# Late weight maxima, natively multiplied first units, a redealt last stage and a split output in an eight-core attention, MoE and quantised feed-forward kernel

## The chip, the cores and the metric

The kernel runs on the 8 cores of one Trainium2 chip. The metric is the device time in microseconds (us) of the slowest core; the cores exchange nothing. The engines are named as the profile names them: PE (TensorE matmuls and transposes, with PEld for its weight loads), DVE (VectorE), ACT (ScalarE), POOL (GpSimd) and SP (SyncE, which here only issues transfers).

## The reference

Four residual steps over x of shape (4, 256, 256), each on a layer-normed input (the helpers' setup is cut):

```python
def _L0_xattn_ref(x, k, v, Wh, wg_w, wo_w, gn_gamma, gn_beta):   # k = v = ctx
    Q, K, V = (einsum('bshd,hde->bshe', heads(t), Wh) for t in (x, k, v))
    masked = einsum('bshe,bthe->bhst', Q, K) / sqrt(hd) * Dn      # decay mask
    A = maximum(abs(masked.sum(axis=0)), 1.0)                     # sum over the batch
    O = einsum('hst,bthe->bshe', A, V).reshape(b, s, dim)
    Y = (O - mu) / sqrt(var + GN_EPS) * gn_gamma + gn_beta
    return relu(x @ wg_w) * Y @ wo_w

def _L0_ffn_ref(x, gate_w, w13, w2, sw13, sw2):                   # 16 experts, top 6
    combine = top-6 softmax shares of x @ gate_w.T
    out = sum over experts of combine[:, e] * (silu(g_e) * u_e @ w2_e.T)
    return out + swiglu(x, sw13, sw2)                             # 176 columns each

def _L1_xattn_ref(q, k, v, gamma):                                # 8 heads over the sequence axis
    sm = softmax(einsum('bhdq,bhdl->bhql', qh, kh) / sqrt(32))
    return gamma * einsum('bhql,bhdl->bhdq', sm, vh)

def _L1_ffn_ref(x, w_gate_up, w_down):                            # 1408x256 and 256x704
    # _ste(v): round(v / scale) * scale, scale = row maximum of |v| / 127
    gate, up = split(_ste(x) @ _ste(w_gate_up).T)
    return _ste(silu(gate) * up) @ _ste(w_down).T
```

## The kernel before

Each core owns 32 of the 256 positions of each of the 4 sequences, so 128 token rows of 256 columns, one row per partition. All weights are streamed to every core. The order of work on each engine is written out by hand, and semaphores link the engines; there is no scheduler. The stages are these.

**First attention.** PE forms Wh times its transpose, the scores against all 1024 context tokens (`L867`), the values (`L856`), the mask and fold (`L877`), the product with the values (`L889`). DVE does the group norm (`L520`, `L523`), POOL the gate times gamma and beta, and PE the projection. PE also runs matmuls on zeros (`L825`, the helper `warm`) between the steps.

**MoE in 18 units.** Two shared units and 16 experts of 176 hidden columns. For the unit `k`, the weights arrive as `up_raw`; ACT casts them to a high part `up_hi` (`L719`), POOL subtracts to get the low part `up_lo` (`L430`), and PE does three reduced-precision products, high by high, low by high and high by low (`L923`, two matmuls each). ACT takes the SiLU (`L773`), DVE multiplies (`hidden`, `L559`), PE transposes (`L938`), DVE copies out (`hidden_copy`, `L569`) and PE adds the down product (`L948`) into one accumulator. `RAWS = 12` and `WBUFS = 6` set the buffers of raw and of split weights.

**Quantising the last stage's weights,** woven into the units on DVE: `w1n` has 11 row blocks of 128x256, `w2n` 2 of 128x704. `weight_rows` takes the row maxima (`L579`), `weight_scales` the 13 scales and their inverses (`L584`, `L585`), `scale_weights` multiplies and adds a rounding constant (`L592`), `round_weights` takes it off again into bf16 (`L599`), and PE transposes (`L955`). The tables say at which unit each piece stands:

```python
            ROWS_AT, SCALE_AT, ROUND_AT = ([k + i for i in range(len(PIECES))] for k in (4, 10, 11))
            extra = {s: [lambda i=i: weight_rows(PIECES[i][3])] for i, s in enumerate(ROWS_AT)}
            for s in range(UNITS + 1):
                if s < UNITS:
                    hidden(s)
                if s >= 1:
                    hidden_copy(s - 1)
                for f in extra.get(s, ()):
                    f()
```

**Second attention.** 16 score matmuls against keys padded with zeros so that four batch rows share one tile (`L995`), DVE maxima (`L625`), eight ACT exponentials (`L787`), POOL and DVE scaling (`L463`, `L649`), PE transposes (`L1002`, `L1023`) and the product with the values (`L1011`).

**Quantised feed-forward.** The token rows are scaled and rounded on DVE (`L659` to `L668`), PE makes gate and up (`L1047`), DVE multiplies by token and row scales (`L676`, four pieces), ACT takes the SiLU, POOL one half of the product (`L469`), DVE the maxima and the rounding (`L698`), PE the down product (`L1065`), DVE the scales (`L705`) and the residual (`L710`). SP issues one output transfer (`L403`).

**Transfers.** SP issues every load in a fixed order, some waiting for a free raw buffer: x, Wh transposed, constants, context, Wh, gate weights, group-norm vectors, first unit, projection weights, units 1 to 7, down part 0, `w1n`, unit 8, down part 1, unit 9, `w2n`, units 10 and 11, down part 2, the core's keys and values, units 12 to 17 with down parts 3 and 4. A unit's weights are 0.36 MB, a down part 0.655 MB, `w1n` 1.44 MB, `w2n` 0.72 MB. Without the scales that go out and come back, 14.58 MB are loaded.

## Time and profile before

| quantity | value |
|---|---|
| device time, median of 3 runs | 98.66 us (98.65 to 99.52) |
| span of the profiled execution, slowest core (5) | 95.6 us |
| spans of the 8 cores | 93.3 to 95.6 us |
| busy on the page's core: PE, DVE, ACT, POOL | 78.3, 56.5, 42.1, 42.3 us |
| bytes moved | 15.65 MB, mean 164 GB/s |

The profile covers one execution; its own device time isn't recorded apart from its span, so the span is set beside the median. The page is that of core 2; the rows of the trace below are of core 5, whose span is longest, if nothing else is said. Busy time is an average over stages; in the rows, an idle time in brackets carries the engine and line that ended it.

### The profile page before, as it was taken

To read this page: it belongs to the slowest core of one execution; us is meant where nothing else is said; L and a number is where in the kernel's file an instruction comes from. 1 tells how busy PE (TensorE), PEld (TensorE's weight loads), DVE (VectorE), ACT (ScalarE), POOL (GpSimd) and SP (SyncE) were. 2 spreads that over 40 slices of the span, in tenths; PEclk is the share of its full clock that TensorE was granted. 3 is DMA by queue.
4 is the path that set the end of the run, shared out by engine and by line. 5 is a ranking of instruction groups with operands and counts; after the bars stand their busy time and mean duration, and the time that the engine had idled before them with its cause. 6 is when DMAs were issued, how large, how long until landed. Compare 5 with 4: busy or idle time off the path is not lost.

```text
span 95.5 us, 1390 instructions; the slowest of 8 cores (93.3 to 95.6 us)
## 1 busy us (share of the span) xinstructions
PE 78.3 (82%) x465; PEld 56.8 (60%) x465; DVE 56.5 (59%) x135; ACT 42.1 (44%) x88; POOL 42.3 (44%) x50
## 2 busy tenths in 40 slices
PE   5941899793999999999677069999999999999860
PEld 1320659560559989999446049899767845544430
DVE  1410020967264759765399999979434883939650
ACT  6011036490314895630835340122966988633010
POOL 6310000769999079993499929000030560303010
PEclk9999759999999999999999955599999999999999
DMA  1999999999999999999983006300000000000001
GB/s 54 92 255 280 314 323 299 325 328 291 317 337 341 279 308 301 302 348 311 310 273 135 7 3 210 151 0 0 0 7 0 0 0 0 0 0 0 0 0 55
DMA packets 7744, 15.65 MB, mean 164 GB/s; under 512 B 813, under 2 KB 4026, under 8 KB 7738
## 3 DMA queue, kind: packets, MB, share of 16 engines
q1 hardware_dynamic: 7738, 15.57, 53.2%
q8 instruction: 3, 0.05, 0.2%
q14 instruction: 3, 0.02, 0.2%
HBM read 15.43 MB, written 0.14 MB: 163 GB/s over the span
## 4 chain that ended last, share of the span: by engine, by line
PE 49%; DVE 19%; POOL 13%; DMA 8%; issue 6%; SPq 2%; ACT 0%; DVEq 0%; POOLq 0%
PE bank L923 12%; PE bank L948 11%; POOL up_lo L430 10%; DMA arena<-wh_dram 8%; DVE w1n L592 5%; PE bank L856 4%; PE bank L995 4%; PE bank L825 3%; PE bank L938 2%; PE bank L1002 2%; DVE arena L676 2%; DVE attn L512 2%; PE bank L867 2%; DVE sw L584 2%; POOL rstd L423 2%
## 5 line engine op out<-in xcount | busy, mean ns | idle before, releaser
L430 POOL TENSOR_TENSOR up_lo<-up_raw,up_hi 128x704 fp32r<-128x704 f32 (+1 forms) x18 | 30.6, 1727 | 18.5 <-ACT up_hi L719 18.5
L719 ACT CAST up_hi<-up_raw 128x704 fp32r<-128x704 f32 (+1 forms) x18 | 13.7, 779 | 8.9 <-DMA up_raw<-moe_up_dram 8.9
L825 PE MATMUL bank<-zeros_b 128*128 128x512 bf16 x55 | 14.7, 407 | 1.2 <-DVE zeros_b L498 1.2
L948 PE MATMUL bank<-down_w,hid_t 128*128 128x256 f32 x50 | 15.1, 417 | 0.1
L773 ACT ACTIVATE sg<-bank,rstd 128x176 f32<-128x176 f32 x18 | 7.2, 408 | 11.4 <-PE bank L923 8.5
L923 PE MATMUL bank<-up_hi,xt_hi 128*128 128x352 f32 (+1 forms) x36 | 11.8, 412 | 0.2
L948 PEld LDWEIGHTS bank<-down_w,hid_t 128*128 128x128 f32 x50 | 9.1, 206 | 1.7 <-DVE hid_t L569 0.8
L938 PE MATMUL bank<-cst,hid 128*128 128x128 f32 x25 | 5.7, 288 | 4.3 <-DVE hid L559 4.3
L825 PEld LDWEIGHTS bank<-zeros_b 128*128 128x128 bf16 x55 | 5.4, 102 | 6.5 <-DVE zeros_b L498 1.2
L923 PE MATMUL bank<-up_lo,xt_hi 128*128 128x352 f32 (+1 forms) x36 | 9.2, 340 | 0.0
L923 PE MATMUL bank<-up_hi,xt_lo 128*128 128x352 f32 (+1 forms) x36 | 9.1, 334 | 0.0
L422 POOL TENSOR_SCALAR veps<-mv 128x1 f32<-128x1 f32 x5 | 1.1, 222 | 17.0 <-DVE mv L486 16.9
L569 DVE COPY hid_t<-bank 128x128 f32<-128x128 f32 (+1 forms) x18 | 6.0, 336 | 4.0 <-PE bank L938 4.0
L592 DVE TENSOR_SCALAR w1n<-w1n,isw 128x256 f32<-128x256 f32 x11 | 8.3, 803 | 0.0
L923 PEld LDWEIGHTS bank<-up_hi,xt_hi 128*128 128x128 f32 x36 | 6.9, 205 | 1.8 <-POOL up_lo L430 0.8
L559 DVE SCALAR_TENSOR_TENSOR hid<-bank,comb,sg 128x176 f32<-128x176 f32 x16 | 6.2, 389 | 2.8 <-ACT sg L773 2.8
L856 PE MATMUL bank<-arena 128*128 128x128 f32 x32 | 5.0, 312 | 2.5 <-DMA arena<-wh_dram 2.5
L923 PEld LDWEIGHTS bank<-up_lo,xt_hi 128*128 128x128 f32 x36 | 6.8, 204 | 0.0
L938 PEld LDWEIGHTS bank<-cst,hid 128*128 128x128 f32 x25 | 3.6, 146 | 5.3 <-DVE hid L559 4.9
L923 PEld LDWEIGHTS bank<-up_hi,xt_lo 128*128 128x128 f32 x36 | 6.6, 197 | 0.0
L856 PEld LDWEIGHTS bank<-arena 128*128 128x128 f32 x32 | 4.4, 216 | 3.6 <-DMA arena<-wh_dram 2.7
L463 POOL TENSOR_SCALAR arena<-arena,rsums 128x256 f32<-128x256 f32 x6 | 2.8, 482 | 3.9 <-DVE rsums L631 3.9
(153 smaller groups left out, 116.6 us busy)
## 6 DMA issues: line engine op xcount, KB each, us to landing
up_raw<-moe_up_dram SPq DMA_DIRECT2D x17, 352.0 KB, 12.2
down_w<-moe_down_dram SPq DMA_DIRECT2D x5, 640.0 KB, 13.3
w1n<-w_dram SPq DMA_DIRECT2D x1, 1408.0 KB, 17.8
arena<-ctx_t_dram SPq DMA_DIRECT2D x2, 512.0 KB, 7.0
sw_b<-sw_dram SPq DMA_DIRECT2D x1, 832.0 KB, 4.2
w2n<-w_dram SPq DMA_DIRECT2D x1, 704.0 KB, 13.7
up_raw<-moe_first_dram SPq DMA_DIRECT2D x1, 368.0 KB, 7.7
arena<-wg_dram SPq DMA_DIRECT2D x1, 256.0 KB, 8.5
```

The lines of the kernel that those rows point to most:

```text
L430: nc.gpsimd.tensor_tensor(up_lo[:, k % WBUFS, 0:w], up_raw[:, k % RAWS, 0:w], up_hi[:, k % WBUFS, 0:w].bitcast(F32), ALU.subtract).then_in ...
L559: nc.vector.scalar_tensor_tensor(out=out_cols, in0=g[:, EI:UP], scalar=share, in1=sg[:, e % 2, :], op0=ALU.mult, op1=ALU.mult).then_inc(hi ...
L569: nc.vector.tensor_copy(hid_t[:, e % HTS, 0:w], HT_PS[e % 2][:, 0:w]).then_inc(hid_copied, 1)
L592: nc.vector.tensor_scalar(src[:, r, :], src[:, r, :], isw[:, c:c + 1], MAGIC, ALU.mult, ALU.add).then_inc(w_scaled4, 1)
L719: nc.scalar.copy(up_hi[:, k % WBUFS, 0:w], up_raw[:, k % RAWS, 0:w]).then_inc(w_hi, 1)
L773: nc.scalar.activation(sg[:, e % 2, :], GU[e % GUS][:, 0:EI], ACT.Silu, scale=rstd[:, 2:3]).then_inc(silu_done, 1)
L825: mm(bank[b][:], zeros_b[:, 0:P], zeros_b[:], start=True, stop=True)
L856: last = mm(V_PS[h][pair][:, o:o + HD], ctxt[:, h, t:t + P], wh_s[:, h, :], start=True, stop=True)
L923: last = mm(GU[e % GUS][:, 0:n], a[:, c, :], w[:, e % WBUFS, c * n:(c + 1) * n], start=k == 0, stop=k == 3 * KD - 1)
L938: last = nc.tensor.transpose(HT_PS[e % 2][:, o:o + P], hid[:, j * P:(j + 1) * P], ident)
L948: last = mm(ACC, hid_t[:, e % HTS, o:o + P], down_w[:, j, :], start=False, stop=j == CH - 1)
L995: last = mm(S_BANK[b][:, q * S:(q + 1) * S], xn[:, q * P:(q + 1) * P], keys[:, b, :], start=True, stop=True)
```

## The change

- **Loads.** Wh transposed, the group-norm vectors, keys, values and gamma are no longer loaded; PE transposes Wh, POOL makes the identity matrix (`affine_select`), keys and values come from the context, whose own positions now stand first. All weights are laid out contiguously per partition. The total falls by 0.72 to 13.86 MB. `w1n` (in two parts, rows 0 to 5 and 6 to 10) and `w2n` now come at the end of the load order, with down parts 3 and 4 among them.
- **Group norm.** POOL folds gamma and beta into the projection weights (`wog`, `wob`), with a column for the mean; PE forms the beta product. The second layer norm's centring comes out of the projection.
- **First units.** Units 0 and 1 (`NATIVE = 2`) are one plain fp32 product each from `up_raw`, without cast or subtraction. `WBUFS` is 8. Fewer matmuls on zeros stand between the steps.
- **Weights of the last stage.** The maxima of `w1n` stand at units 13 to 16, those of `w2n` at 17 and behind the loop. ACT scales `w1n` rows 0 to 5, POOL rows 6 to 10 and `w2n`; nothing is rounded by itself, as PE transposes fp32 and ACT takes the constant off while it copies. Unit 17's up product stands ahead of the last downs.
- **Second attention.** `rstd` is multiplied into the keys by DVE; each score matmul contracts over the 32 rows of one batch row alone, 8 in place of 16; `probs_out(0)` stands behind the last probabilities.
- **Last stage.** The token rounding doesn't wait for `rstd`; ACT and POOL take one of the four dequantised pieces; the rounding is in three parts; the residual enters the down product's accumulator through an identity matmul.
- **Output.** Columns 128 to 255 go from SP, 0 to 127 from ACT.

The diff, cut to its core:

```diff
-WBUFS = 6
+WBUFS = 8
 RAWS = 12
 GUS = 5
-WARM_START = 6
-WARM_GN = 6
-WARM_LN = 6
-WARM_LN3 = 4
-WARM_QUANT = 10
+WARM_START = 8
+WARM_CST = 1
+WARM_COPY = 1
+WARM_GN = 1
+NATIVE = 2
+WARM_SCORES = 5
+WARM_QUANT = 4
 WARM_HIDDEN = 16
 WARM_TURN = 2
...
+        W1_SPLIT = 6
+        ROWS_AT = [13, 14, 15, 16]
+        SCALE_GROUPS = [range(0, 6), range(6, R1)]
...
             sp.dma_start(xres[:], x).then_inc(x_in, 16)
-            sp.dma_start(wht_s, wh_t.rearrange("h e d -> e h d")).then_inc(wht_in, 16)
+            sp.dma_start(wh_s, wh).then_inc(wh_in, 16)
+            for i in range(2):
+                t = slice(i * 2 * S, (i + 1) * 2 * S)
+                sp.dma_start(ctxt[:, 0, t], ctx_t[0:P, t]).then_inc(ctxt_in[i], 16)
+            sp.dma_start(ctxt[:, 1, :], ctx_t[P:2 * P, :]).then_inc(ctxt_in[2], 16)
             sp.dma_start(cst[:], consts).then_inc(cst_in, 16)
-            sp.dma_start(ctxt[:, 0, :], ctx_t[0:P, :]).then_inc(ctxt_in[0], 16)
-            sp.dma_start(wh_s, wh.rearrange("h d e -> d h e")).then_inc(wh_in, 16)
...
             up_weights(0)
-            sp.dma_start(wo_s, wo.rearrange("(c p) n -> p c n", p=P)).then_inc(wo_in, 16)
             for k in range(1, 8):
                 up_weights(k)
             down_weights(0)
-            sp.dma_start(w1n[:], w1.rearrange("(r p) d -> p r d", p=P)).then_inc(w1_in, 16)
-            up_weights(8)
+            for k in range(8, 12):
...
+            for k in range(8, 12):
+                up_weights(k)
             down_weights(1)
-            up_weights(9)
-            sp.dma_start(w2n[:], w2.rearrange("(c p) i -> p c i", p=P)).then_inc(w2_in, 16)
...
+            down_weights(3)
+            sp.dma_start(w1n[:, 0:W1_SPLIT, :], w1[:, 0:W1_SPLIT, :]).then_inc(w1_in[0], 16)
+            down_weights(4)
+            sp.dma_start(w1n[:, W1_SPLIT:, :], w1[:, W1_SPLIT:, :]).then_inc(w1_in[1], 16)
+            sp.dma_start(w2n[:], w2).then_inc(w2_in, 16)
...
-            for half in y_ready:
-                sp.wait_ge(half, 1)
-            sp.dma_start(out, xres[:]).then_inc(out_done, 16)
+            sp.wait_ge(y_ready, KD)
+            sp.dma_start(out[:, P:], o4[:, P:]).then_inc(out_done, 16)
             sp.wait_ge(out_done, 16)
+            sp.wait_ge(out_done_act, 16)
 
         @block.gpsimd
...
+            a, b = SCALE_GROUPS[1].start, SCALE_GROUPS[1].stop
+            pool.wait_ge(inverses_ready, 2)
+            link(nc.gpsimd.tensor_scalar(isw[:, a:b], sw_inv[:, a:b], QMAX, 0.0, ALU.mult, ALU.add))
+            for r in SCALE_GROUPS[1]:
+                nc.gpsimd.tensor_scalar(w1n[:, r, :], w1n[:, r, :], isw[:, r:r + 1], MAGIC, ALU.mult, ALU.add).then_inc(w_scaled_pool, 1)
...
+            pool.wait_ge(isw_low_ready, 1)
+            for c in range(KD):
+                nc.gpsimd.tensor_scalar(w2n[:, c, :], w2n[:, c, :], sw[:, QROWS + c:QROWS + c + 1], MAGIC,
+                                        ALU.mult, ALU.add).then_inc(w_scaled_pool, 1)
             for b in range(B - 1):
                 pool.wait_ge(rsum_ready, b + 1)
-                for q in range(ST):
+                for q in range(ST if b < 2 else 1):
                     nc.gpsimd.tensor_scalar(prob[:, b, q, :], prob[:, b, q, :], rsums[:, b, q:q + 1], 0.0,
...
+            pool.wait_ge(x4_copied, 1)
+            pool.wait_ge(sw_in, 16)
+            nc.gpsimd.tensor_tensor(wrel[:], xres[:], sw_b[:, QROWS * P:], ALU.mult).then_inc(x4_divided, 1)
+
+            pool.wait_ge(up4_rows, 1)
+            link(nc.gpsimd.tensor_tensor(us[:, 0:HALF4], us[:, 0:HALF4], sw_b[:, I4:I4 + HALF4], ALU.mult))
             pool.wait_ge(silu4_done, 1)
-            pool.wait_ge(up4_read, 1)
...
             def weight_rows(rows):
                 if 0 in rows:
-                    dve.wait_ge(w1_in, 16)
+                    dve.wait_ge(w1_in[0], 16)
+                if W1_SPLIT in rows:
+                    dve.wait_ge(w1_in[1], 16)
                 if R1 in rows:
...
+            def weight_inverses(rows):
+                a, b = rows[0], rows[-1] + 1
                 dve.wait_ge(vstep, n[0])
-                link(nc.vector.tensor_scalar(sw[:], sw_max[:], 1.0 / QMAX, QEPS, ALU.mult, ALU.max))
-                nc.vector.reciprocal(isw[:], sw[:]).then_inc(sw_ready, 1)
-
-            def scale_weights(i):
-
-                src, _, rows, cols = PIECES[i]
-                dve.wait_ge(sw_ready, 1)
-                for r, c in zip(range(rows.start, rows.stop), cols):
-                    nc.vector.tensor_scalar(src[:, r, :], src[:, r, :], isw[:, c:c + 1], MAGIC,
-                                            ALU.mult, ALU.add).then_inc(w_scaled4, 1)
-
-            def round_weights(i):
-
-                src, dst, rows, cols = PIECES[i]
-                dve.wait_ge(w_scaled4, cols[-1] + 1)
-                nc.vector.tensor_scalar(dst[:, rows, :], src[:, rows, :], -MAGIC, None, ALU.add).then_inc(w_rounded, 1)
-
-            extra = {s: [lambda i=i: weight_rows(PIECES[i][3])] for i, s in enumerate(ROWS_AT)}
-            extra[ROWS_AT[-1]].append(weight_scales)
-            for i, s in enumerate(SCALE_AT):
-                extra.setdefault(s, []).append(lambda i=i: scale_weights(i))
-            for i, s in enumerate(ROUND_AT):
-                extra.setdefault(s, []).append(lambda i=i: round_weights(i))
+                link(nc.vector.tensor_reduce(sw_top[:, a:b], sw_max[:, a:b, :], AX.X, ALU.max))
+                nc.vector.reciprocal(sw_inv[:, a:b], sw_top[:, a:b]).then_inc(inverses_ready, 1)
+
+            extra = {s: [lambda i=i: weight_rows(PIECES[i][2])] for i, s in enumerate(ROWS_AT)}
+            extra[UNITS - 1] = [lambda: weight_rows(PIECES[W1_PIECES][2])]
+            extra[14].append(lambda: weight_inverses(SCALE_GROUPS[0]))
             gate_top()
...
+                if s == UNITS - 1:
+                    weight_inverses(SCALE_GROUPS[1])
...
+            weight_rows(PIECES[W1_PIECES + 1][2])
...
-            norm(3, ACC).then_inc(xn3_ready, 1)
+            centred(3, ACC).then_inc(xn3_ready, 1)
+            dve.wait_ge(vstep, n[0])
+            link(nc.vector.tensor_scalar(sw[:, R1:QROWS], sw_max[:, R1:, 0], 1.0 / QMAX, QEPS, ALU.mult, ALU.max))
+            nc.vector.reciprocal(sw[:, QROWS:], sw[:, R1:QROWS]).then_inc(isw_low_ready, 1)
+            dve.wait_ge(rstd_ready, 4)
+            dve.wait_ge(keys_copied, 1)
+            nc.vector.tensor_scalar(keys[:], keys[:], rstd[:, 3:4], None, ALU.mult).then_inc(keys_scaled, 1)
...
-            probs_out(0)
...
+                scaled(B - 1, q)
+            probs_out(0)
...
+            SCALE_AT = {15: range(0, 2), 16: range(2, 4), 17: range(4, 6)}
...
+            act.wait_ge(y_ready, 1)
+            act.dma_start(out[:, 0:P], o4[:, 0:P]).then_inc(out_done_act, 16)
...
+            def up_native(e):
+
+                pe.wait_ge(raw_in[e], 16)
+                n = columns(e)
+                for c in range(KD):
+                    pe.wait_ge(x2t_copied, c + 1)
+                    last = mm(GU[e][:, 0:n], x2t[:, c, :], up_raw[:, e, c * n:(c + 1) * n], start=c == 0, stop=c == KD - 1)
+                last.then_inc(gu_done, 1)
...
+            for e in range(NATIVE):
+                up_native(e)
...
+                if s == UNITS - 2:
+                    up(UNITS - 1)
...
+            for q in range(ST):
+                pe.wait_ge(wq_copied, 3 + q)
+                if q:
+                    pe.wait_ge(sw_copied, 1)
+                for b in range(B):
+                    rows = slice(b * R, (b + 1) * R)
+                    last = mm(SCORES[b][q], xn[rows, q * P:(q + 1) * P], keys[rows, :], start=True, stop=True)
...
+            pe.wait_ge(xw_ready, 1)
...
+                mm(DN_PS[n], ident, wy[:, n * P:(n + 1) * P], start=True, stop=False)
```

DVE, from unit 12 to 16 in the kernel before: `L579` is a weight maximum, `L592` a scaling of three row blocks, `L599` a rounding, `L559` and `L569` a unit's product and copy.

```order
L579 TENSOR_REDUCE sw_max<-w2n 128x1
L584 TENSOR_SCALAR sw<-sw_max 128x13
L585 RECIPROCAL isw<-sw 128x13
L559 SCALAR_TENSOR_TENSOR hid<-bank,comb,sg 128x176
L569 COPY hid_t<-bank 128x128
L592 TENSOR_SCALAR w1n<-w1n,isw 128x256 x3
L559 SCALAR_TENSOR_TENSOR hid<-bank,comb,sg 128x176
L567 COPY sw_rows<-bank 13x128
L569 COPY hid_t<-bank 128x256
L592 TENSOR_SCALAR w1n<-w1n,isw 128x256 x3
L599 TENSOR_SCALAR w1r<-w1n 128x768
L559 SCALAR_TENSOR_TENSOR hid<-bank,comb,sg 128x176
```

DVE in the changed kernel, from the copy of unit 14 to the end of the units: `L654` is a weight maximum, `L660` and `L661` the inverses, `L632` and `L640` a unit's product and copy.

```order
L640 COPY hid_t<-bank 128x128
L654 TENSOR_REDUCE sw_max<-w1n 128x3
L632 SCALAR_TENSOR_TENSOR hid<-bank,comb,sg 128x176
L640 COPY hid_t<-bank 128x256
L654 TENSOR_REDUCE sw_max<-w1n 128x2
L632 SCALAR_TENSOR_TENSOR hid<-bank,comb,sg 128x176
L660 TENSOR_REDUCE sw_top<-sw_max 128x5
L661 RECIPROCAL sw_inv<-sw_top 128x5
L640 COPY hid_t<-bank 128x128
L654 TENSOR_REDUCE sw_max<-w2n 128x1
L640 COPY hid_t<-bank 128x256
L654 TENSOR_REDUCE sw_max<-w2n 128x1
```

The scaling and rounding have left DVE, and the maxima have moved to the last four units and behind them.

PE, from the group norm to the first units, in the kernel before: `L825` are matmuls on zeros, `L838` transposes, `L902` the projection, `L910` puts the residual into the accumulator.

```order
L825 MATMUL bank<-zeros_b 128x512 x6
L838 MATMUL bank<-cst,wy 128x128 x2
L825 MATMUL bank<-zeros_b 128x512 x2
L902 MATMUL bank<-arena,wyt 128x256 x2
L825 MATMUL bank<-zeros_b 128x512 x6
L838 MATMUL bank<-cst,xn 128x128 x2
L910 MATMUL bank<-xres,cst 128x256
L923 MATMUL bank<-up_hi,xt_hi 128x368 x2
L923 MATMUL bank<-up_lo,xt_hi 128x368 x2
L923 MATMUL bank<-up_hi,xt_lo 128x368 x2
L923 MATMUL bank<-up_hi,xt_hi 128x352 x2
```

PE at the same place in the changed kernel: `L942` are matmuls on zeros, `L1035` the projection, `L1041` transposes of the normed rows, `L1102` of the keys, `L1049` the two plain units.

```order
L942 MATMUL bank<-zeros_b 128x512
L1029 MATMUL bank<-ident,wy 128x128 x2
L942 MATMUL bank<-zeros_b 128x512
L1035 MATMUL bank<-wog,wyt 128x128 x2
L1035 MATMUL bank<-wog,wyt 128x129 x2
L1041 MATMUL bank<-ident,xne 128x128
L1102 MATMUL bank<-ident,arena 128x128 x2
L1041 MATMUL bank<-ident,xne 128x128
L1049 MATMUL bank<-up_raw,x2t 128x368 x2
L1049 MATMUL bank<-up_raw,x2t 128x352 x2
L1061 MATMUL bank<-up_hi,xt_hi 128x352 x2
L1061 MATMUL bank<-up_lo,xt_hi 128x352 x2
```

Of fourteen matmuls on zeros two remain, and the first two units take four matmuls where they took twelve.

## Rows read from the trace of the kernel before

**Rows 1.** Span and granted clock of each core
```profile
core 5: 95.6 us, clock 0.982
...
core 7: 94.4 us, clock 0.957
```

**Rows 2.** Windows of core 5: length, engines' busy time, granted clock, DMA share, GB/s
```profile
0.00:13.60 13.60, 10.48 (x43) 5.84 (x44) 1.97 (x6) 3.18 (x6) 2.63 (x13) 1.00 0.80 219
13.60:27.78 14.18, 11.77 (x95) 7.78 (x94) 7.80 (x15) 6.47 (x11) 9.88 (x11) 1.00 0.98 308
27.78:45.60 17.82, 17.76 (x106) 16.77 (x106) 11.86 (x33) 9.04 (x18) 13.19 (x8) 1.00 1.01 312
```

**Rows 3.** Chain of waits, core 5: start, length, what
```profile
33.74 13.11 DMA up_raw<-moe_up_dram
...
51.72 4.88 DVE w1n L592 x3
```

**Rows 4.** Timeline of PE and VectorE, core 5: start, length, instructions
```profile
9.28 2.07 PE L856 MATMUL bank<-arena 128*128 128x128 f32 x8 [1.59 <-DMA arena<-wh_dram]
...
21.73 1.81 DVE L523 SCALAR_TENSOR_TENSOR wy<-wy,rstd,wbet 128x256 f32<-128x256 f32 x1 [0.50 <-POOL rstd L423]
...
27.78 0.60 PE L923 MATMUL bank<-up_hi,xt_hi 128*128 128x368 f32 x2
...
44.77 0.67 PE L923 MATMUL bank<-up_hi,xt_hi 128*128 128x352 f32 x2
...
58.55 1.15 PE L923 MATMUL bank<-up_hi,xt_hi 128*128 128x352 f32 x2
```

**Rows 5.** VectorE groups, forms apart: count, busy us, mean ns, idle before
```profile
L559 DVE SCALAR_TENSOR_TENSOR hid<-bank,comb,sg 128x176 f32<-128x176 f32 x16 | 6.2, 391 | 4.6 <-ACT sg L773 4.5
...
L569 DVE COPY hid_t<-bank 128x128 f32<-128x128 f32 x11 | 3.1, 282 | 0.4 <-PE bank L938 0.4
...
L569 DVE COPY hid_t<-bank 128x256 f32<-128x256 f32 x7 | 2.9, 420 | 2.3 <-PE bank L938 2.3
...
L579 DVE TENSOR_REDUCE sw_max<-w1n 128x3 f32<-128x768 f32 x3 | 2.8, 944 | 0.0
...
L579 DVE TENSOR_REDUCE sw_max<-w2n 128x1 f32<-128x704 f32 x2 | 1.7, 874 | 0.0
...
L579 DVE TENSOR_REDUCE sw_max<-w1n 128x2 f32<-128x512 f32 x1 | 0.7, 686 | 0.0
```

**Rows 6.** Timeline of ACT, core 5: a cast that waited for its weights
```profile
53.84 0.78 ACT L719 CAST up_hi<-up_raw 128x704 fp32r<-128x704 f32 x1 [1.22 <-DMA up_raw<-moe_up_dram]
```

**Rows 7.** Timeline of PE and VectorE, core 5: last down product, free scaling
```profile
68.64 1.13 PE L948 MATMUL bank<-down_w,hid_t 128*128 128x256 f32 x4
...
57.37 0.86 DVE L592 TENSOR_SCALAR w1n<-w1n,isw 128x256 f32<-128x256 f32 x3
```

**Rows 8.** Timeline of the attention, core 5, and its scores in the chain
```profile
72.07 3.72 PE bank L995 x16
...
73.97 0.47 ACT L787 ACTIVATE arena<-bank,nmx 128x256 f32<-128x256 f32 x1 [0.85 <-DVE nmx L625]
...
77.54 0.20 ACT L787 ACTIVATION_READ_ACCUMULATOR arena<-bank,nmx 128x1 f32 x1
...
79.08 1.65 PE L1011 MATMUL bank<-arena,vals_t 128*32 128x256 f32 x16
```

**Rows 9.** Timeline of the last stage, core 5, and the output's DMA
```profile
83.40 0.29 DVE L668 TENSOR_SCALAR xq<-xm 128x256 bf16<-128x256 f32 x1
...
85.34 2.06 DVE L676 SCALAR_TENSOR_TENSOR arena<-bank,sx,sw_b 128x352 f32<-128x352 f32 x4 [1.65 <-PE bank L1047]
...
86.56 0.93 POOL L469 TENSOR_TENSOR arena<-arena 128x352 f32<-128x352 f32 x1 [4.22 <-ACT arena L813]
...
93.09 0.29 DVE L710 TENSOR_TENSOR xres<-xres,o 128x128 f32<-128x128 f32 x1
...
out_dram<-xres SPq DMA_DIRECT2D x1, 128.0 KB, 1.7
```

734 lines of the change are left out of this document (422 added, 312 removed).

## The prediction, made before the changed kernel ran

> **What bounds the kernel now.** I read the spans of the cores first, then the windows by stage, then the chain of waits, and the timelines of the places that it names. The spans [rows 1] say which core to follow: core 5 ends last, at 95.6 us. The median time is 98.66, so 3.06 us lie around the span; I leave them unchanged. By core 7, at 94.4, cores differ by some 1.2 us.
>
> In the windows [rows 2] the reader should see that the transfers run at 308 to 312 GB/s from 13.6 to 45.6, with a DMA share near 1, while PE is busy for 17.76 of 17.82 us in the third window. Until 45.6 two resources are full at once. What comes then is neither: the chain [rows 3] first waits 13.11 us, up to 46.85, for one unit's weights, which stand in the queue behind 1.44 MB of w1n and 0.72 MB of w2n; then it goes through DVE's scaling of three row blocks, 4.88 us. The same three blocks took 0.86 us at 57.37 [rows 7]. In the first case POOL was subtracting low parts, in the second it was idle. So the stretch up to the last down product, which ends at 68.64 + 1.13 = 69.77 [rows 7], holds a late load and a stall on DVE. PE then came out of the stall at half its clock: two matmuls took 1.15 us at 58.55 against 0.67 at 44.77 [rows 4].
>
> **First part: the start, and whether it counts.** Removed are the wait of 1.59 us for Wh, now second in the queue, the slow first values (eight took 2.07 us, of which I count 0.9 as lost), DVE's 1.81 us beside POOL (L523), and eight of the twelve matmuls of the first two units, about 1.7 us of two units [rows 4]; 6 us in all. A unit takes (44.77 - 27.78) / 11 = 1.54 us on the average [rows 4]. Before, unit 13 would start at 44.77 + 2 x 1.54 = 47.9 if nothing were late; with its product, SiLU and multiplication DVE would be free for the first maximum at about 50.5. Six us earlier is 44.5. The new operations (the identity on POOL, Wh turned on PE, the beta product) have no row; I bound them between nothing and 2.5 us together, which is the slack up to the load below, and take nothing.
>
> **Second part: the loads now set the units' end.** By the windows 13.6 us x 219 GB/s = 2.98 MB have moved at 13.6, and 14.18 x 308 more, 7.35 MB, at 27.78; then 312 GB/s [rows 2]. Changed, rows 0 to 5 of w1n are complete with 11.83 MB, rows 6 to 10 with 13.14, w2n with 13.86. At those rates the bytes have moved at 27.78 + 4.48 / 0.312 = 42.1, 46.3 and 48.6 us. But a transfer lands later than this count, since those behind it share the queue's engines. The unit that the chain waits for is complete with 11.47 MB, by the count at 41.0, and landed at 46.85 [rows 3]: 5.9 us late. Unit 16 is complete with 14.22 MB, 49.8 by the count, and its cast began, having waited for it, at 53.84 [rows 6]: 4.0 late. I take 4.9, their middle, for the first part, and 4.0 for the other two, near the queue's end: 47.0, 50.3 and 52.6. The ends are 46.1 and 48.0 for the first part.
>
> From 47.0 DVE's own order is the chain, priced by its groups [rows 5]. Maximum 0.94, unit 0.39, copy 0.42, maximum 0.94, inverses 0.35 (two small operations, an estimate), unit 0.39 and copy 0.28: 50.7, so the second part, at 50.3, is there. Maximum 0.94, 0.39, 0.42, the two-block maximum 0.69, the last unit 0.39, inverses 0.35, copy 0.28: 54.2, w2n is there. Its maximum 0.87 and the last copy 0.42: 55.5. The last down product, 1.13 [rows 7]: 56.6 instead of 69.77, **-13.2 us**. The scaling that DVE loses costs it nothing here: ACT does six blocks in gaps between SiLUs, POOL five after the last inverses. The old stall can't come back in it, since no two-sided scaling is left on DVE until the keys. What is late next is the load: each us later is a us.
>
> **Third part: the second attention.** Before, the exponentials start 73.97 - 69.77 = 4.2 us after the last down, run to 77.74 and the values' product ends at 80.73, 3.0 later [rows 8]. Changed, centring and the keys' scaling are ready 2.1 us after the last down (statistics, POOL's root beside the centring, two small scales, 0.35 for the keys). Scores come as four side by side: 3.72 us for sixteen before [rows 8], and I take 0.3 for the first half and 0.4 for its maximum; the exponentials start at 2.9. The keys' scaling, though, is ready at the moment when POOL starts the 704 columns of w2n. What a two-sided operation of DVE pays there the two L592 rows show: (4.88 - 0.86) / 3 = 1.3 us for each [rows 3, 7]. Who is first is open, so I take half, 0.65: start at 3.55, end at 7.3. Behind them the last scaling, the moved copy and the final copy take 1.7, the product 1.65: 10.6 instead of 10.96, **-0.35 us**. The bounds are -1.0 (no collision) and +2.4 (the scores not side by side: eight of 16 at 3.72 / 16 each and the maxima behind all of them, with a full collision).
>
> The Trainium skill, SBUF — State Buffer, section "SBUF: two separate sides", calls the port that VectorE and GpSimd share an exclusive lock, by which the one that comes later waits for the other's whole instruction. This trace agrees in the 4.88 against 0.86 us; by the rule alone, with POOL first, the time would come out at 84.6, with DVE first at 83.3.
>
> **Fourth part: the last stage.** The rounding L668, 0.29, and the wait for rstd with its small scale, about 0.5, leave the path: -0.8. One dequantised piece of four leaves DVE, 2.06 / 4 = 0.52. The residual's addition, 0.29, goes into the accumulator. Half the output, 64 KB instead of 128, takes between 1.0 and 1.7 us (128 KB took 1.7); I take -0.2 [rows 9]. POOL's half product, 0.93, keeps its place and now follows a second one of its kind, up to 0.9 later than before; I take the piece as hidden behind DVE's other three, 1.54 us, and +0.9 is the bound. Sum **-1.8 us**.
>
> The Trainium skill, DMA: Bandwidth & Descriptors, section "Issuing engines are not separate DMA queues", says that a second issuing engine saves only the issue. By it the output's two halves gain nothing in transfer and the time would be 84.1; no run here shows two queues yet.
>
> **The sum.** 95.6 - 13.2 - 0.35 - 1.8 = 80.25. The slowest of eight cores decides, and a die's queue may be later than core 5's; I add 0.6, half of the 1.2 between the cores [rows 1]. With 3.06 around the span: 83.9 us.
>
> **Rivals.**
> - *The clock falls in the new tail.* PE now waits for DVE from 47 to 56, and after the old stall it ran at half [rows 4]. For it: the matmuls on zeros that stood there are fewer. Against it: PE's own work is short in this tail. Price: the last downs 1.13 and the attention's transposes and product, some 1.65 + 0.6, doubled in part: +1.7, 85.6 us.
> - *The change doesn't do what it says: the load is late.* The stall on DVE becomes a wait for w1n of the same kind. With 5.9 us of lag for each part instead of 4.9 and 4.0, and the new contiguous rows no faster, all parts land 1 to 1.9 later, +1.9, 85.8 us. Against it: the rate was full already, and the total is 0.72 MB smaller.
> - *Attention dear:* full collision and scores not side by side, +2.4, so 86.3 us with little else.
> - *Better:* the lag is near 4.0 for the first part too (-0.9), DVE's operations overlap by some hundredths each (16 of them, -0.9), and no core is slower than this one (-0.6): 81.5 us.
> - *Slower than before:* without twelve of fourteen matmuls on zeros the clock isn't granted at the group norm and PE stays at half through the units. A unit then costs 1.54 x 1.15 / 0.67 = 2.64, +1.1 [rows 4]. 16 units are +17.6, less 2.5 of slack against the load, +15.1: this alone gives 99.0 us, and with scores and values doubled too, +5.4, 104. It decides from 16 units on. Against it: units keep PE busy without a gap, and in the third window it was granted in full [rows 2].
>
> **How the numbers follow.** Chances: the forecast 0.47, clock 0.15, late load 0.13, attention 0.10, better 0.12, slower 0.03. The likeliest gives 83.9. The range goes from 80.8, a little below the better case for the unpriced gains in the last stage, to 88.0, two of the dear cases together; it leaves out the slow case and other combinations, not over 2 in 10. About 1% is what a measurement of this kernel can tell from no change: faster by more 0.96, within it 0.01, slower by more 0.03.
>
> **What would show it.** The changed profile should have its last down end near 56.6 with DVE's first w1n maximum at 47.0, just after its load; no DVE scaling above 1 us before it; from there to the values' product 10.6; from there to the end 13.1. The first unit should start near 21 to 22. I am wrong if the maxima wait for POOL or units rather than for the load, or if the windows show a low clock between 20 and 45.

## The result, and the profile after

The changed kernel takes 79.9 us (79.72 and 80.09) against 98.9 before on the same chip: a ratio of 0.807, with an interval of 0.800 to 0.814. In two of its four executions cores of one die ran at a lower granted clock (about 0.84) and the time was 86.1 to 86.2 us; such executions are left out here and below. The prediction was 83.9, with a range of 80.8 to 88.0: the direction was right and the gain was too small by 4.0 us.

First the spans and the granted clock of two cores in the changed kernel (the clock that TensorE gets, as a share of full speed: 1.00 is its level of 2.4 GHz, 0.50 that of 1.2 GHz); the slowest is core 6, and the rows below are of it where nothing else is said:

```profile
core 5: 77.2 us, clock 1.000
...
core 6: 78.3 us, clock 1.000
```

78.3 us where core 5 took 95.6 [rows 1], and a clock of 1.000 where it was 0.982. The profiled execution took 80.09, so 1.79 us lie around its span.

The windows by stage, columns as in [rows 2] (length, then PE, PEld, DVE, ACT and POOL busy, granted clock, DMA share, GB/s):

```profile
0.00:13.60 13.60, 11.80 (x74) 7.89 (x75) 3.67 (x12) 4.62 (x9) 3.75 (x20) 1.00 0.72 205
...
13.60:19.98 6.38, 6.10 (x64) 4.51 (x63) 3.73 (x12) 3.26 (x9) 3.90 (x6) 1.00 1.00 306
...
19.98:45.00 25.02, 24.75 (x138) 22.30 (x138) 11.91 (x41) 17.09 (x36) 24.65 (x17) 1.00 1.00 315
...
45.00:54.94 9.94, 9.76 (x55) 8.03 (x55) 8.31 (x20) 6.22 (x16) 3.21 (x7) 1.00 0.38 134
```

From the first unit at 19.98 to 45.00 PE is busy for 24.75 of 25.02 us, and for 9.76 of the next 9.94, at full clock throughout. The reader should set this beside the stretch from 45.6 in the old kernel, where PE waited: now nothing makes PE wait for as much as 0.3 us at a time from the first unit to the last down product. POOL is as full: it is busy for 24.65 of the same 25.02 us, nearly all of it the subtractions of the low parts (the row of POOL L472 below), which end at 45.91. Unit 17's product starts at 47.62, 1.71 us later. So PE sets the pace at the end of the units, and POOL is the next limit, close behind.

The timeline of PE (start, length, instructions):

```profile
19.98 2.66 PE L1049 MATMUL bank<-up_raw,x2t 128*128 128x368 f32 x8
...
53.81 1.13 PE L1083 MATMUL bank<-down_w,hid_t 128*128 128x256 f32 x4
...
63.91 1.07 PE L1192 MATMUL bank<-arena,vals_t 128*32 128x256 f32 x16 [0.60 <-DVE arena L730]
```

The first unit starts at 19.98 (27.78 before, [rows 4]), the last down ends at 53.81 + 1.13 = 54.94 (69.77 before, [rows 7]), the values' product at 64.98 (80.73 before, [rows 8]).

The timeline of DVE, and of POOL, at the maxima and at the keys, POOL's subtractions, and one cast of ACT that waited for its unit's weights:

```profile
44.79 0.29 DVE L640 COPY hid_t<-bank 128x128 f32<-128x128 f32 x1 [1.22 <-PE bank L1073]
...
45.00 0.95 DVE L654 TENSOR_REDUCE sw_max<-w1n 128x3 f32<-128x768 f32 x1
...
49.67 0.95 DVE L654 TENSOR_REDUCE sw_max<-w1n 128x3 f32<-128x768 f32 x1 [0.46 <-DMA w1n<-w_dram]
...
56.58 0.35 DVE L689 TENSOR_SCALAR keys<-keys,rstd 128x256 f32<-128x256 f32 x1 [0.16 <-POOL rstd L465]
...
56.64 1.84 POOL L515 TENSOR_SCALAR w2n<-w2n,sw 128x704 f32<-128x704 f32 x2
...
21.06 24.85 POOL L472 TENSOR_TENSOR up_lo<-up_raw,up_hi 128x704 fp32r<-128x704 f32 x15
...
27.15 0.78 ACT L792 CAST up_hi<-up_raw 128x704 fp32r<-128x704 f32 x1 [1.13 <-DMA up_raw<-moe_up_dram]
```

The issue of the first part of w1n, and its time to landing:

```profile
27.67 0.74 SPq L431 DMA_DIRECT2D w1n<-w_dram  x1
...
w1n<-w_dram SPq DMA_DIRECT2D x1, 768.0 KB, 16.8
```

It landed at 27.67 + 16.8 = 44.5. DVE took the first maximum at 45.00, directly behind a copy that had waited 1.22 us for PE's transposition, not for the load. Only the third maximum, at 49.67, waited for a load, 0.46 us.

The chain of waits (start, length, what):

```profile
29.39 20.25 DMA w1n<-w_dram
...
55.42 1.58 ACT w1q L798 x3
```

It runs through the load of w1n's second part, issued at 29.39 and landed at 49.64, and so names the transfer as the costliest piece, 20.25 us. How little that piece decides is told by the wait at its end, 0.46 us.

The loads do decide which core is the slowest. From the first unit to the last down's end core 6 took 34.96 us, the others 33.88 to 34.50. About 0.5 of its extra us came behind ACT's cast at 27.15, which waited 1.13 for a unit's weights and had a SiLU behind it that PE needed; about 0.5 more came with the 0.46 us of the third maximum.

The last stage: DVE's dequantised pieces and the second of its two maxima, POOL's two products, the two output transfers (KB, us to landing):

```profile
69.12 1.60 DVE L754 SCALAR_TENSOR_TENSOR arena<-bank,sx,sw_b 128x352 f32<-128x352 f32 x3 [0.71 <-PE bank L1209]
...
72.17 0.52 DVE L766 TENSOR_REDUCE sh<-arena 128x1 f32<-128x352 f32 x1 [0.27 <-POOL arena L534]
...
69.98 0.94 POOL L532 TENSOR_TENSOR arena<-arena,sw_b 128x352 f32<-128x352 f32 x1 [0.70 <-ACT arena L920]
...
70.99 1.15 POOL L534 TENSOR_TENSOR arena<-arena 128x352 f32<-128x352 f32 x1
...
out_dram<-o ACTq DMA_DIRECT2D x1, 64.0 KB, 1.6
...
out_dram<-o SPq DMA_DIRECT2D x1, 64.0 KB, 1.6
```

| stretch | before, core 5 | after, core 6 | change | predicted |
|---|---|---|---|---|
| to the first unit | 27.78 | 19.98 | -7.80 | about -6 |
| to the last down's end | 69.77 | 54.94 | -14.83 | -13.2 |
| from there to the values' product | 10.96 | 10.04 | -0.92 | -0.35 |
| from there to the end of the span | 14.87 | 13.32 | -1.55 | -1.8 |

### The profile page after: what moved, and what is told of

Its sections match the earlier page's. It is cut to its first block, busy times and chain, and to the rows that moved or that the text cites. A ratio compares the mean times of both kernels' runs of the same rounds, so it can differ in the third digit from the quotient of the medians.

```text
span 78.3 us, 1402 instructions; the slowest of 8 cores (76.9 to 78.3 us)
## 1 busy us (share of the span) xinstructions
PE 70.4 (90%) x458; PEld 53.8 (69%) x461; DVE 42.8 (55%) x127; ACT 45.3 (58%) x106; POOL 45.4 (58%) x65
## 4 chain that ended last, share of the span: by engine, by line
DMA 36%; PE 25%; DVE 10%; POOL 10%; SPq 6%; ACT 5%; issue 4%; DVEq 0%
DMA w1n<-w_dram 26%; DMA arena<-ctx_t_dram 10%; POOL up_lo L472 6%; PE bank L1083 4%; PE bank L1096 3%; PE bank L970 3%; ACT arena L895 2%; SPq L416 2%; ACT w1q L798 2%; PE bank L1156 2%; POOL arena L534 1%; DVE arena L717 1%; PE bank L1192 1%; PE bank L1016 1%; PE bank L942 1%
## 5 line engine op out<-in xcount | busy, mean ns | idle before, releaser
L472 POOL TENSOR_TENSOR up_lo<-up_raw,up_hi 128x704 fp32r<-128x704 f32 x16 | 26.5, 1694 | 0.0
L792 ACT CAST up_hi<-up_raw 128x704 fp32r<-128x704 f32 x16 | 12.3, 781 | 5.2 <-DMA up_raw<-moe_up_dram 5.2
L1083 PE MATMUL bank<-down_w,hid_t 128*128 128x256 f32 x50 | 13.7, 386 | 0.0
L942 PE MATMUL bank<-zeros_b 128*128 128x512 bf16 x36 | 11.0, 436 | 1.5 <-DVE zeros_b L556 1.2
L1061 PE MATMUL bank<-up_hi,xt_hi 128*128 128x352 f32 x32 | 10.2, 400 | 0.0
L640 DVE COPY hid_t<-bank 128x128 f32<-128x128 f32 (+1 forms) x18 | 6.1, 338 | 7.0 <-PE bank L1073 6.8
L632 DVE SCALAR_TENSOR_TENSOR hid<-bank,comb,sg 128x176 f32<-128x176 f32 x16 | 6.3, 395 | 4.6 <-ACT sg L875 4.6
L942 PEld LDWEIGHTS bank<-zeros_b 128*128 128x128 bf16 x39 | 4.1, 109 | 5.6 <-issue 2.0
L1061 PE MATMUL bank<-up_hi,xt_lo 128*128 128x352 f32 x32 | 7.8, 325 | 0.0
L1061 PE MATMUL bank<-up_lo,xt_hi 128*128 128x352 f32 x32 | 7.8, 323 | 0.0
L1073 PE MATMUL bank<-ident,hid 128*128 128x128 f32 x25 | 5.6, 277 | 0.4 <-DVE hid L632 0.4
L1073 PEld LDWEIGHTS bank<-ident,hid 128*128 128x128 f32 x25 | 3.4, 140 | 1.4 <-DVE hid L632 1.1
L895 ACT ACTIVATE arena<-bank,nmx 128x256 f32<-128x256 f32 x8 | 3.7, 473 | 0.8 <-DVE nmx L693 0.8
## 6 DMA issues: line engine op xcount, KB each, us to landing
w1n<-w_dram SPq DMA_DIRECT2D x1, 768.0 KB, 16.8
```

Source lines behind the costliest of these rows:

```text
L472: nc.gpsimd.tensor_tensor(up_lo[:, i, :], up_raw[:, k % RAWS, 0:KD * UP], up_hi[:, i, :].bitcast(F32), ALU.subtract).then_inc(w_lo, 1)
L632: nc.vector.scalar_tensor_tensor(out=out_cols, in0=g[:, EI:UP], scalar=share, in1=sg[:, e % 2, :], op0=ALU.mult, op1=ALU.mult).then_inc(hi ...
L640: nc.vector.tensor_copy(hid_t[:, e % HTS, 0:w], HT_PS[e % 2][:, 0:w]).then_inc(hid_copied, 1)
L792: nc.scalar.copy(up_hi[:, (k - NATIVE) % WBUFS, :], up_raw[:, k % RAWS, 0:KD * UP]).then_inc(w_hi, 1)
L895: nc.scalar.activation(prob[:, b, q, :], SCORES[b][q], ACT.Exp, bias=nmx[:, b, q:q + 1], accum_out=sums[:, b, q:q + 1]).then_inc(exp_done, 1)
L942: mm(bank[b][:], zeros_b[:, 0:P], zeros_b[:], start=True, stop=True)
```

## The experiments

The theory after the result: PE's units, not the load, set the end of the units, so the earlier start counts in full; the late loads are needed so that no unit waits, and the scaling has to leave DVE. The rivals stand with each run.

**Later start.** Eight more matmuls on zeros:

```diff
+            warm(8, 3)
             for e in range(NATIVE):
                 up_native(e)
```

> The changed kernel with eight more matmuls on zeros between the second layer norm and the first unit, about 1.75 us by the 0.22 that one takes at full clock; the computation is the same. Theory (PE's units reach the maxima just when the weights land, so a later start counts nearly in full): 81.3 to 81.7. Rival (the step on record: the load sets the end of the units and the start has some 2.5 us of slack): 79.9 to 80.4.

Measured: 82.03 us in the middle (81.76 to 82.38), 2.1 above the changed kernel, on another chip, and more than either forecast. The slowest core, 6, can't be set beside the changed kernel's: PE was busy without a gap from 31 to 45 at a granted clock of 0.82, where the changed kernel's cores stand at 1.00. On cores 4 and 5 it was 1.00 in both runs. The window of core 6, then on core 5 the first unit and the last down, in this run and behind them in the changed kernel:

```profile
31.00:45.00 14.00, 14.00 (x73) 13.04 (x72) 4.67 (x14) 6.46 (x13) 14.00 (x9) 0.82 0.97 319
...
21.21 2.58 PE L1049 MATMUL bank<-up_raw,x2t 128*128 128x368 f32 x8
...
53.70 1.13 PE L1083 MATMUL bank<-down_w,hid_t 128*128 128x256 f32 x4
...
20.04 2.66 PE L1049 MATMUL bank<-up_raw,x2t 128*128 128x368 f32 x8
...
52.79 1.13 PE L1083 MATMUL bank<-down_w,hid_t 128*128 128x256 f32 x4
```

On core 5 the first unit starts 1.17 us later and the last down ends 0.91 later; on core 4 it is 1.31 and 1.06. So some 0.25 us of the delay is absorbed (units 4 and 5 stand just behind POOL's subtractions) and the rest arrives at the end, where the prediction's slack of 2.5 us would have taken all of it. The theory holds nearly in full at equal clock; the rest of the 2.1 us is not the delay's: it goes with the lower clock. The run no_start_zeros below gives the cleaner sight: there the eight cores start their first units between 19.85 and 21.10, at granted clocks of 0.994 to 1.000, and each ends its last down 33.87 to 33.90 us later.

**Old place of the loads.** w1n and w2n back between the units' weights:

```diff
             down_weights(0)
+            sp.dma_start(w1n[:, 0:W1_SPLIT, :], w1[:, 0:W1_SPLIT, :]).then_inc(w1_in[0], 16)
+            sp.dma_start(w1n[:, W1_SPLIT:, :], w1[:, W1_SPLIT:, :]).then_inc(w1_in[1], 16)
+            up_weights(8)
+            down_weights(1)
+            up_weights(9)
+            sp.dma_start(w2n[:], w2).then_inc(w2_in, 16)
...
```

> The changed kernel with the loads of w1n and w2n back at their old places in the queue (behind down part 0 and behind unit 9); everything else, the late maxima too, stays. Theory (the load order frees the units: 79.9 us with w1n and w2n last): now unit 17's weights are the last to land, at 49 to 51 us, and cast, subtraction, product, SiLU, multiplication, turn, copy and down still follow, some 6 us, so the last down ends at 56 to 57 in place of 54.9 and the time is 81.4 to 82.4. Rival (DVE's own list of late maxima sets the end, whatever the order of the loads): DVE no longer waits for the second part of w1n, 0.5 us, so 79.4 to 79.9.

Measured: 87.5 us (86.88 to 87.66), 7.6 above the changed kernel (7.4 by the spans, 85.7 and 78.3), three times what the theory had expected; the chips differ, and down parts 1 and 3 moved back with the loads. The windows of its slowest core, two PE rows, and the ACT row behind the first of them:

```profile
28.00:34.00 6.00, 2.65 (x14) 1.85 (x12) 0.73 (x2) 1.27 (x3) 3.35 (x3) 0.85 0.99 317
...
34.00:40.00 6.00, 4.61 (x14) 4.01 (x15) 1.69 (x5) 3.62 (x7) 4.33 (x3) 0.50 1.01 330
...
31.69 0.33 PE L1076 MATMUL bank<-ident,hid 128*128 128x128 f32 x1 [2.34 <-DVE hid L635]
...
35.39 0.48 PE L1076 MATMUL bank<-ident,hid 128*128 128x128 f32 x1 [2.39 <-DVE hid L635]
...
30.11 0.78 ACT L795 CAST up_hi<-up_raw 128x704 fp32r<-128x704 f32 x1 [3.77 <-DMA up_raw<-moe_up_dram]
```

The loss isn't at the end, where the expectation put it, but just behind the place of the loads: ACT's cast waited 3.77 us for a unit whose weights stood behind w1n, and the SiLU of an earlier unit stood behind that cast; so PE waited 2.34 and then 2.39 us for products that hung on such SiLUs, was busy for 2.65 of 6 us, and ran at a granted clock of 0.50 from 34 to 40. What the load order gives is the unbroken run of the units, clock included.

**One part alone, in the kernel before: ACT scales.**

```diff
-            for i, s in enumerate(SCALE_AT):
-                extra.setdefault(s, []).append(lambda i=i: scale_weights(i))
...
+                if e in SCALE_AT:
+                    src, _, rows, cols = PIECES[SCALE_AT.index(e)]
+                    act.wait_ge(sw_ready, 1)
+                    for r, c in zip(range(rows.start, rows.stop), cols):
+                        nc.scalar.activation(src[:, r, :], src[:, r, :], ACT.Copy, bias=MAGIC, scale=isw[:, c:c + 1]).then_inc(w_scaled4, 1)
```

> The kernel before with one part of the change alone: the 13 scalings of w1n and w2n move from DVE to ACT, at the same units; the loads, the maxima and the rounding stay. Theory (DVE's stall of 4.88 us at 51.7 counts on top of the late loads): the last unit's weights land at 54.7 as before and some 6 us of work follow, so the last down ends at 61 to 64 in place of 69.8 and the time falls by 5 to 8 us. Rival (the late unit weights alone hold the end, the stall lies in their shadow): it falls by 0 to 2 us.

Measured: 94.2 us (93.52 to 94.69) against 97.6 on the same chip, a ratio of 0.965 (0.956 to 0.974). Its chain:

```profile
34.83 13.01 DMA up_raw<-moe_up_dram
...
50.41 1.68 DVE sw L584
...
56.73 1.31 ACT w1n L778 x3
...
65.39 1.15 PE bank L951 x4
```

3.4 us, between the two forecasts: the stall of 4.88 us [rows 3] is gone, but the load of 13 us and DVE's 1.68 beside POOL stay, and ACT's own scalings now stand on the chain, 2.9 us in all. The last down ends at 66.5. So 3.4 is what this move of the scaling gives here, not the bare worth of the stall.

**The other part alone, in the kernel before: late loads and maxima,** scaling and rounding by DVE behind the units.

```diff
-        ROWS_AT, SCALE_AT, ROUND_AT = ([k + i for i in range(len(PIECES))] for k in (4, 10, 11))
+        ROWS_AT, SCALE_AT, ROUND_AT = ([k + i for i in range(len(PIECES))] for k in (12, 18, 18))
...
+            sp.dma_start(w1n[:], w1.rearrange("(r p) d -> p r d", p=P)).then_inc(w1_in, 16)
+            sp.dma_start(w2n[:], w2.rearrange("(c p) i -> p c i", p=P)).then_inc(w2_in, 16)
```

> The kernel before with the other part alone: w1n and w2n are loaded last, the maxima stand at units 12 to 17 and all scaling and rounding on DVE behind the last unit. Theory (load order frees the units, but scaling must leave DVE to pay): the unit weights are there by 43, the units end at about 57, then 13 scalings at 0.29 or 0.58 and 6 roundings at 0.54, some 7 us, stand ahead of the second attention: its statistics start at about 64 in place of 69.8, 4 to 7 us faster. Rival (without DVE's relief the order is worth nothing): within 2 us of before.

Measured: 98.48 to 99.57 us, a ratio of 1.016 (1.006 to 1.026): no gain, and rather a loss of 1.5 us. The theory's 4 to 7 us falls, and the rival, within 2 us of before, holds. DVE at the first maximum, the first scaling and the attention's statistics, PE at the scores, and their window:

```profile
51.75 0.95 DVE L579 TENSOR_REDUCE sw_max<-w1n 128x3 f32<-128x768 f32 x1 [1.48 <-DMA w1n<-w_dram]
...
61.09 0.86 DVE L592 TENSOR_SCALAR w1n<-w1n,isw 128x256 f32<-128x256 f32 x3
...
68.33 0.42 DVE L485 BATCH_NORM_STATS2 bn<-bank 128x6 f32<-128x256 f32 x1
...
70.59 6.39 PE L998 MATMUL bank<-keys,xn 128*128 128x256 f32 x16 [1.92 <-DVE xn L495]
...
70.50:77.00 6.50, 6.41 (x17) 5.18 (x18) 2.25 (x6) 2.58 (x10) 0.97 (x3) 0.58 0.00 0
```

The last down ends early, at 62.4, but the scaling and rounding from 61.09 to 68.33 stand ahead of the statistics, which start 1.5 us earlier than before, not 4 to 7; and PE, which waited 1.92 us just before, does the scores at a granted clock of 0.58, 6.39 us for the 16 matmuls that took 3.72 [rows 8]; on two cores of this run they took 3.72 again. So neither part gives the gain by itself: the loads may go last only because the scaling has left DVE.

**The keys beside POOL.** A small fill on DVE lets POOL's scaling of w2n begin first:

```diff
             dve.wait_ge(keys_copied, 1)
+            nc.vector.memset(xm[:], 0.0)
```

> The changed kernel with one small fill (128x256) on DVE ahead of the scaling of the keys, so that POOL's scaling of w2n begins first; nothing else. Theory (DVE's scaling and POOL's lock each other out for a whole instruction): the scaling of the keys takes about 1.2 in place of 0.35, the scores start 1.1 to 1.3 later, 81.0 us. Rival (no lock between these two): only the fill is lost, 0.2 to 0.3, 80.2.

Measured: 79.54 and 79.16 us, no slower than the changed kernel. POOL's row, and DVE's scaling of the keys:

```profile
55.87 1.98 POOL L515 TENSOR_SCALAR w2n<-w2n,sw 128x704 f32<-128x704 f32 x2
...
56.09 0.23 DVE L690 TENSOR_SCALAR keys<-keys,rstd 128x256 f32<-128x256 f32 x1
```

POOL had begun at 55.87, and the keys' scaling took 0.23 us at 56.09. The theory falls: DVE isn't held. POOL pays a little: its two scalings took 1.90 to 1.99 us here, against 1.68 in the next run, where no such operation of DVE stood beside them. A second run put a subtraction with two inputs, like the one in the old stall, at the same moment:

```diff
             pool.wait_ge(isw_low_ready, 1)
+            pool.wait_ge(gu_done, UNITS)
+            k = UNITS - 1
+            i = (k - NATIVE) % WBUFS
+            nc.gpsimd.tensor_tensor(up_lo[:, i, :], up_raw[:, k % RAWS, 0:KD * UP], up_hi[:, i, :].bitcast(F32),
+                                    ALU.subtract)
```

> The changed kernel with the small fill ahead of the keys' scaling, as in the run keys_late, and with POOL doing one more subtraction of 128x704 with two inputs at that moment, whose output nobody reads, ahead of its scaling of w2n. Theory (what locks DVE out is POOL's operation with two inputs, as in the stall of the kernel before, not its scaling with one): the keys' scaling of 0.23 to 0.35 ends only with POOL's subtraction, 1.2 to 1.7 us. Rival (the scaling of the keys is not of the kind that is locked out): 0.23 to 0.4 again.

```profile
55.84 1.67 POOL L517 TENSOR_TENSOR up_lo<-up_raw,up_hi 128x704 fp32r<-128x704 f32 x1
...
56.18 1.48 DVE L695 TENSOR_SCALAR keys<-keys,rstd 128x256 f32<-128x256 f32 x1
```

The same scaling now took 1.48 us and ended only behind POOL's subtraction (1.47 or 1.48 on all eight cores, where keys_late has 0.23 on all); the one execution took 81.19. In this place it is POOL's operation with two inputs that holds DVE, and the one with a single input doesn't.

**Time and span of the kernel before in one execution.**

> The kernel before once more, for the time and the span of the same execution. If what lies around the span is 1.7 to 2.4 us, as in all other runs, the 3.06 us of the prediction came from setting a span beside the median of other executions, and the changed kernel gained nothing there. Rival (the change shortens what lies around the span): 2.8 to 3.2.

```profile
core 7: 96.6 us, clock 0.929
```

That execution took 98.46 us, so 1.86 lie around its span. The 3.06 of the prediction came from two different executions.

**Layout of w1n and w2n.** The old row-major layout at the new place:

```diff
-            sp.dma_start(w1n[:, 0:W1_SPLIT, :], w1[:, 0:W1_SPLIT, :]).then_inc(w1_in[0], 16)
+            w1v, w2v = w1.rearrange("(r p) d -> p r d", p=P), w2.rearrange("(c p) i -> p c i", p=P)
+            sp.dma_start(w1n[:, 0:W1_SPLIT, :], w1v[:, 0:W1_SPLIT, :]).then_inc(w1_in[0], 16)
...
```

> The changed kernel with w1n and w2n read from the old row-major layout, in pieces of 1 KB (w1n) and 2.8 KB (w2n) per row, at the new place in the queue. Theory (the contiguous layout made the loads land only 2 us behind their byte count where 4 to 6 had been forecast): the parts of w1n land 1.5 to 3 us later, DVE's maxima wait, 81.0 to 82.5. Rival (the place near the end of the queue is the reason, not the layout): the same landings within 0.5, 79.9 to 80.2.

Measured: 80.67 and 81.02 us, 0.8 and 1.1 above the changed kernel, but on the chip of late_start and again with a lowered clock on six cores; the two at full clock have spans of 76.7 and 77.0, no longer than in the changed kernel.

```profile
45.76 0.29 DVE L641 COPY hid_t<-bank 128x128 f32<-128x128 f32 x1 [1.47 <-PE bank L1074]
...
w1n<-w_dram SPq DMA_DIRECT2D x1, 768.0 KB, 17.0
```

The first part of w1n takes 17.0 us to land where the contiguous one took 16.8, and DVE's copy ahead of the first maximum again waited for PE. The layout of these two isn't the reason why the loads came sooner than forecast; their place in the queue is the rival that is left.

**No zeros at the start** (`WARM_START = 0`).

> The changed kernel without the eight matmuls on zeros at its start; the computation is the same. Theory (they buy the full clock for the first attention, and a later start counts in full at the end): the first attention runs at half clock for some us, the first unit starts 2 to 3.5 us later and the time is 82 to 83.5. Rival (the slower case of the prediction: without zeros the clock stays at half into the units): over 90. Second rival (the clock at the start is worth nothing): 79.7 to 80.2.

Measured: 80.3 to 81.11 us, 80.35 in the middle, 0.45 more than the changed kernel, on another chip. PE's first values, second values and first unit on its slowest core, and the window of the first:

```profile
7.18 1.92 PE L970 MATMUL bank<-arena 128*128 128x128 f32 x8
...
9.74 1.29 PE L970 MATMUL bank<-arena 128*128 128x128 f32 x8
...
20.93 2.66 PE L1049 MATMUL bank<-up_raw,x2t 128*128 128x368 f32 x8
...
6.00:8.00 2.00, 2.00 (x9) 1.76 (x10) 0.00 (x0) 0.37 (x1) 0.26 (x1) 1.00 0.98 302
```

Eight values took 1.92 us at 7.18 and, from 9.74 on, 1.29, so part of the first attention ran slowly; the first unit started at 20.93, 0.95 later. The full speed comes by itself before the units: the theory's 2 to 3.5 us were too much, and the slower case of the prediction doesn't follow from these zeros. What a core loses at the start it keeps: from the first unit to the last down's end all eight cores take 33.9 us.

**One output transfer.**

```diff
-            sp.dma_start(out[:, P:], o4[:, P:]).then_inc(out_done, 16)
+            sp.dma_start(out, o4[:]).then_inc(out_done, 16)
```

> The changed kernel with one output transfer of 128 KB from SP behind both halves, none from ACT. Theory of the prediction (half a transfer lands sooner, worth about 0.2): 80.1, and with the first half's earlier start up to 80.3. Rival (a second issuing engine saves only the issue): 79.8 to 80.0, no difference that can be told.

```profile
out_dram<-o SPq DMA_DIRECT2D x1, 128.0 KB, 1.7
```

Measured: 79.61 to 80.78 us, 80.6 in the middle, on the chip of late_start, where the changed kernel itself wasn't run; its profiled execution took 79.86, with a span of 78.2. Its cores at full clock have spans of 76.6 to 77.5, no longer than in the changed kernel. 128 KB took 1.7 us to land, each half 1.6. A gain of the split isn't shown; 0.2 us can't be told by these runs.

**The probabilities' copy back in its old place** (`probs_out(0)` ahead of the last scalings).

> The changed kernel with DVE's copy of the first turned probabilities back ahead of the last scalings. Theory (the copy, 0.68 us, stood ahead of the last scalings that PE waits for): the values' product ends 0.2 to 0.6 later, 80.1 to 80.5. Rival (DVE has to wait for PE's turn there anyway and the sum is the same): within 0.2.

```profile
63.84 1.07 PE L1192 MATMUL bank<-arena,vals_t 128*32 128x256 f32 x16 [0.56 <-DVE arena L730]
```

80.07 and 80.0 us; the values' product starts at 63.84 (63.91 changed). The rival holds: that move is worth nothing that these runs can tell.

**The changed kernel once more.**

> The changed kernel once more, as the control for the runs beside it. 79.7 to 80.7, 1.7 to 1.8 us more than the longest span of the same execution.

79.68 us, in one execution, within the spread of the first (79.72 and 80.09).

## Why the prediction was wrong, step by step

The stages in the table account for the span; the rest is the time around it. The prediction had named its own sign of being wrong, that the maxima wait for units rather than for the load, and this is what came.

- **The time around the span: mis-sized by 1.27 us.** The step set one execution's span, 95.6, beside the median of others and kept the 3.06 us. It is 1.86 for the kernel before in one execution and 1.79 for the changed kernel. With 1.86 the old kernel's profiled execution comes to some 97.5 us, an estimate, and the sum would have started there.
- **The second part failed: "the loads now set the units' end".** Its price came out nearly right, -13.2 for -14.83, but for another reason. The lag of 4.9 us was taken from the old kernel, where the late units stood behind w1n and w2n in a queue; by the same count of bytes on the rates of the changed kernel (205, 306 and 315 GB/s) the first part is due at 42.5 and landed at 44.5, 2.0 late and not 4.9. DVE waited for PE and took the first maximum at 45.00, not at 47.0. What set the last down's end, 54.94 in place of 56.6, were the first unit's start and the 34.96 us of PE's units behind it, with POOL's subtractions close to that. The list of DVE's own operations, 8.5 us from the first maximum to the last copy, took 8.75 (45.00 to 53.75); that is partly luck, as the 8.75 hold three waits of 0.17, 0.51 and 0.46 us and the operations overlap. Luck too is the first maximum's nearness to the 44.5 of the first part: the units started 7.8 us earlier, not 6, but a late one costs 1.72 us on PE, not the 1.54 of the average. The step that the start had 2.5 us of slack fell with the load: at equal clock all but some 0.25 us of a delay reaches the end.
- **The first part: size off, and one term in the wrong place.** 6 us were forecast and 7.80 came. The 1.7 us for two plain units lie behind the first unit's start and can't be in it, so what was priced comes to 4.3, and 3.5 us had no term. Nor were the plain units cheaper on PE: they take 2.66 us for eight matmuls, 1.33 each, where a split unit takes 0.97. The two timelines divide the 7.80: the product with the values starts at 14.97 where it was 18.75 (-3.78), the projection at 17.98 where it was 24.51 (-2.75 more), and the last -1.27 lie between it and the first unit. One piece that the prediction didn't see is the multiplication ahead of that product on DVE. Before, it stood beside a two-input subtraction of POOL; now it reads one input from a bank and stands beside a scaling of POOL with one input, and no run here shows which of the two made it shorter:

```profile
16.85 1.85 DVE L512 SCALAR_TENSOR_TENSOR attn<-masked,floored 128x128 f32<-128x128 f32 x1
...
13.68 0.29 DVE L578 SCALAR_TENSOR_TENSOR attn<-bank,floored 128x128 f32<-128x128 f32 x1
```

- **The third part: -0.92 for -0.35.** The half price for a collision at the keys, 0.65, was wrong: DVE isn't held there, even with POOL first. The bound without collision, -1.0, was nearly right.
- **The fourth part: -1.55 for -1.8,** near, but partly by luck. Up to the dequantising 0.47 fell away where 0.8 was forecast, and from the maxima to the scales 0.86 where 0.29 was; the product and the maxima took 0.43 longer, forecast as hidden. DVE's three pieces took 1.60, near the 1.54 of the forecast, and its second maximum then waited 0.27 us for POOL's product (1.15 us at 70.99, behind 0.94 of the dequantising): the cover of POOL's second operation was not quite complete. The output's term of 0.2 isn't shown.
- **The 0.6 us for a slower core** were no term of their own: the table's stages are those of core 6, the slowest, and what it lost, about 1.1 us among the units, stands inside them. The spans of the others are 76.9 to 77.7.

The sum of these: 83.9 - 1.27 - 1.63 - 0.57 + 0.25 - 0.6 = 80.1, the profiled execution's 80.09 (it has to come out, since the stages add up to the span). Right were the order of the sizes, that the old stall wouldn't come back, and the reason against the slower case. On the port that VectorE and GpSimd share: the page SBUF — State Buffer of the Trainium skill, section "SBUF: two separate sides", calls it an exclusive lock. The runs agree for POOL's subtraction with two inputs (1.48 us) and not for its scaling with one (0.23 us), beside which POOL's pair of scalings took 1.90 to 1.99 us in place of 1.68. The 0.65 came from rows of the old stall, where POOL's operation had two inputs, carried over to one with a single input. On the output, DMA: Bandwidth & Descriptors of the Trainium skill, section "Issuing engines are not separate DMA queues", had said that a second issuing engine saves only the issue, and nothing in one_output speaks against it.

## What to carry to other kernels

Loads that are needed last belong last in the queue, but only if the work on them can be done by engines that are free at that point: here the two halves of that change alone gave -3.4 and +1.5 us, and without the load order the changed kernel took 7.6 more, on another chip. Price a wait on a load with the lag of its own place in the new queue, and ask which engine would arrive at that wait, and when; a small delay put in ahead of it tells whether there is slack, if cores of equal granted clock are compared. And start a sum from the time of the same execution whose rows it uses.
